# Adding all down-projection biases ahead of a mixture-of-experts loop, through one matmul with the transposed routing weights

## The chip, the cores and the metric

The kernel runs on one core of a Trainium2 chip, in one launch. The metric is the device time in microseconds (us). A core has TensorE (PE; PEld is its weight load), VectorE (DVE), ScalarE (ACT), GpSimd (POOL) and SyncE (SP), which here only issues DMAs. The engines run side by side and wait for each other through semaphores.

## The reference

A small network of two layers over x of shape 4 x 2048 x 256, float32. Each of the four blocks is `x = layernorm(x + block(x))`: a wave-field attention, a gated mixture of attention experts, a state-space block (Mamba), and a mixture-of-experts feed-forward block. The last one is what the change is about. It takes the first 512 tokens and 8 experts, two expert indices per token:

```python
topk_weights = jnp.take_along_axis(routing_weights, router_indices, axis=1)
...
gate_up = _grouped_mm(grouped, gate_up_proj, expert_sorted)
gate_up = gate_up + gate_up_proj_bias[expert_sorted]
inter = _gpt_oss_swiglu(gate_up)
down = _grouped_mm(inter, down_proj, expert_sorted)
down = down + down_proj_bias[expert_sorted]
down = down * topk_weights.reshape(-1)[sort_idx][:, None]
out = jnp.zeros((M, H), x.dtype).at[sorted_pos].add(down)
```

With c[t, e] the routing weight of expert e times how often token t names it, the result for token t is the sum over e of c[t, e] * (inter_e[t] @ down_e + bias_e).

## The kernel before

The program is a chain of blocks on one core; each block ends in a barrier of all engines. `experts` (from line 1565) is the last one. It works densely: each of the 8 experts computes all 512 tokens, and `cnt[:, i, e]` (128 tokens x 4 tiles x 8 experts) weighs what it adds to the tokens `kept`, called `tok` in the function. All of it is float32. The halving in `cnt` (0.5, line 1667) undoes a factor of 2 in `inter`: the kernel computes tanh(y / 2) + 1 in place of twice the sigmoid.

SP issues the DMAs in order: the gate/up biases `gub`, which are scattered 4-byte elements, the down biases `db` (1 partition x 8 x 256), `router_indices`, `routing_weights`, then for each expert its gate/up weights and its down weights (two DMAs, semaphore `el[e]`). The first four count on one semaphore, `ld`.

TensorE transposes the tokens (line 1614, eight transposes), and then for each expert e runs the gate/up block: 8 matmuls of 128x512, 16 records (line 1638), into banks 0 to 3. Behind it comes `down_proj(e - 1)` (lines 1620 to 1629), one expert late: for each of four token tiles i two matmuls (inter stationary, 256 columns moving, line 1627), and a third with one row: `two` (1 x 128, all 2.0) times `db[:, e, :]` (1 x 256), line 1629, which adds twice the bias. Tile i goes to bank 4 + i. After the loop comes `down_proj(7)`.

The waits on TensorE: gate/up of e waits for `el[e]` and for `iu`, the evacuation of gate and up of e - 1. `down_proj(e)` waits for `ir` (`inter` of e is written) and, per tile, for `du` (the bank is collected).

VectorE computes `cnt` (lines 1657 to 1667) when `ld` is full. Then for each expert it evacuates gate (L1680) and up (L1683) with their biases, clips up (L1687), multiplies by the tanh that ScalarE made (L1691), writes `inter` (L1695), and collects expert e - 1: four L1673, kept = bank * cnt + kept. At the end come the statistics, the root on GpSimd, the scaling and one store. GpSimd fills `two` (line 1607).

Of the kernel before, what the change touches and what calls it, by code (L numbers as in the profile page):

```python
# [10 lines left out]
ALU = mybir.AluOpType  # L11
# [3 lines left out]
P = 128  # L15
BATCH, SEQ, D = 4, 2048, 256
# [3 lines left out]
KC = D // P  # L20
# [7 lines left out]
MOE_E, MOE_TOK, MOE_F = 8, 512, 256  # L28
# [949 lines left out]
def layer1(nc, t, out, top, tile, sem, sems, clear, bank, ident, ones, layer_norm, x2_dram, x2T_dram, bc_dram):  # L978
    with ExitStack() as L:
# [63 lines left out]
        with ExitStack() as s:  # L1043
            experts(nc, t, out, s, tile, sem, bank, ident, ones, kept, layer_norm)
# [520 lines left out]
def experts(nc, t, out, s, tile, sem, bank, ident, ones, tok, layer_norm):  # L1565

    MT = MOE_TOK // P
    st = sem("moe_out_stored")
    ln5 = layer_norm("ln5", s, tok, tiles=MT)
    el = [sem(f"expert_loaded{e}") for e in range(MOE_E)]  # L1570
    gup = tile(s, "gup", [P, KC, MOE_E, 2, MOE_F])
    down = tile(s, "down", [P, MOE_F // P, MOE_E, D])
    gub = tile(s, "gub", [P, MOE_E, 2, KC])
    db = tile(s, "db", [1, MOE_E, D])
    two = tile(s, "two", [1, P])
    ri = tile(s, "ri", [P, MT, 2], I32)
    rif = tile(s, "rif", [P, MT, 2])
    rwt = tile(s, "rwt", [P, MT, MOE_E])
    cnt = tile(s, "cnt", [P, MT, MOE_E])
    x3T = tile(s, "x3T", [P, KC, MOE_TOK])  # L1580
    gate = tile(s, "gate", [P, 2, KC, MOE_TOK])
    up = tile(s, "up", [P, 2, KC, MOE_TOK])
    th = tile(s, "moe_th", [P, 2, KC, MOE_TOK])
    inter = tile(s, "inter", [P, 2, KC, MOE_TOK])
    ld, tr, tc = sem("moe_loaded"), sem("x3_tr"), sem("x3_copied")
    gr, gm, gt, iu, ir, dr, du, rt = (sem(n) for n in (
        "gu_ready", "gate_clipped", "gate_tanh", "gu_used", "inter_ready", "down_ready", "down_used", "route_ready"))
    with nc.Block() as block:  # L1588
        @block.sync
        def _(sp):  # L1590
            with nc.allow_non_contiguous_dma(reason="biases, once"):
                sp.dma_start(gub[:, :, :, :].rearrange("p e g k -> p (e g k)"),
                             t["gate_up_bias"].rearrange("(x p) -> p x", p=P)).then_inc(ld, 16)
            sp.dma_start(db[:, :, :], t["down_bias"].rearrange("(o e) d -> o e d", o=1)).then_inc(ld, 16)
            sp.dma_start(ri[:, :, :], t["router_indices"].rearrange("(i p) k -> p i k", p=P)).then_inc(ld, 16)
            sp.dma_start(rwt[:, :, :], t["routing_weights"].rearrange("(i p) e -> p i e", p=P)).then_inc(ld, 16)
            for e in range(MOE_E):
                sp.dma_start(gup[:, :, e, :, :].rearrange("p k g f -> p k (g f)"),
                             t["gate_up"][e].rearrange("(k p) n -> p k n", p=P)).then_inc(el[e], 16)
                sp.dma_start(down[:, :, e, :], t["down"][e].rearrange("(k p) n -> p k n", p=P)).then_inc(el[e], 16)  # L1600
            sp.wait_ge(ln5.done, 1)
            sp.dma_start(out[0, 0:MOE_TOK, :].rearrange("(i p) d -> p i d", p=P), tok[:, 0:MT, :]).then_inc(st, 16)
            sp.wait_ge(st, 16)

        @block.gpsimd
        def _(pool):
            pool.memset(two[:, :], 2.0).then_inc(sem("two_ready"), 1)  # L1607
            ln5.root(pool, 0)

        @block.tensor  # L1610
        def _(pe):
            for k in range(KC):
                for i in range(MT):
                    last = pe.transpose(bank(k)[:, i * P:(i + 1) * P], tok[:, i, k * P:(k + 1) * P], ident[:, :])
            last.then_inc(tr, 1)
            pe.wait_ge(tc, 1)
            pe.wait_ge(ld, 16 * 4)
            pe.wait_ge(sem("two_ready"), 1)

            def down_proj(e):  # L1620
                pe.wait_ge(ir, e + 1)
                for i in range(MT):
                    if e >= 1:
                        pe.wait_ge(du, MT * (e - 1) + i + 1)
                    o = bank(4 + i)[:, 0:D]
                    for k in range(KC):
                        pe.matmul(o, inter[:, e % 2, k, i * P:(i + 1) * P], down[:, k, e, :], start=(k == 0),
                                  stop=False)
                    pe.matmul(o, two[:, :], db[:, e, :], start=False, stop=True).then_inc(dr, 1)

            for e in range(MOE_E):
                pe.wait_ge(el[e], 2 * 16)
                if e >= 1:
                    pe.wait_ge(iu, e)
                for g in range(2):
                    for m in range(KC):
                        for k in range(KC):
                            last = pe.matmul(bank(2 * g + m), gup[:, k, e, g, m * P:(m + 1) * P], x3T[:, k, :],
                                             start=(k == 0), stop=(k == KC - 1))
                last.then_inc(gr, 1)  # L1640
                if e:
                    down_proj(e - 1)
            down_proj(MOE_E - 1)

        @block.scalar
        def _(act):
            act.wait_ge(tr, 1)
            act.activation(x3T[:, :, :], bank(0, 2).rearrange("p (k n) -> p k n", k=KC), ACT.Copy).then_inc(tc, 1)
            for e in range(MOE_E):
                act.wait_ge(gm, e + 1)  # L1650
                act.activation(th[:, e % 2, :, :], gate[:, e % 2, :, :], ACT.Tanh, scale=ALPHA / 2).then_inc(gt, 1)

        @block.vector
        def _(dve):
            dve.wait_ge(ld, 16 * 4)

            dve.tensor_copy(rif[:, :, :], ri[:, :, :])
            dve.drain()
            for e in range(MOE_E):
                dve.tensor_scalar(gate[:, 0, 0, 2 * MT * e:2 * MT * (e + 1)], rif[:, :, :].rearrange("p i k -> p (i k)"),  # L1660
                                  float(e), None, ALU.is_equal)
            dve.drain()
            for e in range(MOE_E):
                dve.tensor_reduce(cnt[:, :, e], gate[:, 0, 0, 2 * MT * e:2 * MT * (e + 1)]
                                  .rearrange("p (i k) -> p i k", k=2), AX.X, ALU.add)
            dve.drain()
            dve.scalar_tensor_tensor(cnt[:, :, :], cnt[:, :, :], 0.5, rwt[:, :, :], ALU.mult, ALU.mult)
            dve.drain()

            def collect(e):  # L1670
                for i in range(MT):
                    dve.wait_ge(dr, MT * e + i + 1)
                    dve.scalar_tensor_tensor(tok[:, i, :], bank(4 + i)[:, 0:D], cnt[:, i, e:e + 1], tok[:, i, :],  # L1673
                                             ALU.mult, ALU.add).then_inc(du, 1)

            for e in range(MOE_E):
                w = e % 2
                dve.wait_ge(gr, e + 1)
                for k in range(KC):
                    op = dve.tensor_scalar(gate[:, w, k, :], bank(k), gub[:, e, 0, k:k + 1], LIMIT, ALU.add, ALU.min)  # L1680
                op.then_inc(gm, 1)
                for k in range(KC):
                    op = dve.tensor_scalar(up[:, w, k, :], bank(2 + k), gub[:, e, 1, k:k + 1], LIMIT, ALU.add,  # L1683
                                           ALU.min)
                op.then_inc(iu, 1)
                dve.drain()
                dve.tensor_scalar(up[:, w, :, :], up[:, w, :, :], -LIMIT, 1.0, ALU.max, ALU.add)  # L1687
                dve.wait_ge(gt, e + 1)
                dve.drain()

                dve.scalar_tensor_tensor(gate[:, w, :, :], th[:, w, :, :], 1.0, gate[:, w, :, :], ALU.add, ALU.mult)  # L1691
                dve.drain()
                if e >= 2:
                    dve.wait_ge(dr, MT * (e - 1))
                dve.tensor_tensor(inter[:, w, :, :], gate[:, w, :, :], up[:, w, :, :], ALU.mult).then_inc(ir, 1)  # L1695
                if e:
                    collect(e - 1)
            collect(MOE_E - 1)
            ln5.statistics(dve, 0)
            ln5.scale(dve, 0)  # L1700
# [59 lines left out]
```

## Time and profile before

| what | value |
|---|---|
| median of 3 runs | 4425.0 us (4423.42 to 4428.85) |
| the profiled execution, its own time | 4430.39 us |
| its span | 4428.6 us |
| mean granted TensorE clock | 0.933 |
| `experts`, from its first transpose to the end | 4298.0 to 4428.6 us |
| TensorE busy over the span | 81% |
| VectorE busy over the span | 72% |

The profile is of one execution; times in it count from the start of its span, and 1.8 us of the execution's own time lie around the span. A clock of 1.00 is 2.4 GHz, 0.50 is 1.2 GHz. A float32 matmul shows as two MATMUL records and two LDWEIGHTS records, a transpose as one. Durations of records overlap, since matmuls are pipelined; their starts show the pace.

### The profile page before, as it was taken

How to read it: one execution, taken by the hardware profiler on the slowest of the kernel's cores; microseconds unless marked ns; L12 is line 12 of the kernel's file. 1: busy time of each engine (PE TensorE's matmuls, PEld its weight loads, DVE VectorE, ACT ScalarE, POOL GpSimd, SP SyncE). 2: the span in 40 equal slices, each digit the busy share in tenths (PEclk: the TensorE clock that was granted, in tenths of full speed). 3: DMA queues.
4: the chain of work that ended last, by engine and by line, in shares of the span. 5: the costliest groups of instructions: out<-in, count | busy, mean ns of one | idle time of the engine just before them, and what ended most of it. 6: DMA issues, size and time to landing. Idle time of an engine off the chain costs nothing. (4 is left out here: it accounts for less than half of the span.)

```text
span 4428.6 us, 39836 instructions
## 1 busy us (share of the span) xinstructions
PE 3598.1 (81%) x13240; PEld 2044.5 (46%) x13296; DVE 3210.6 (72%) x4775; ACT 1439.7 (33%) x2392; POOL 1799.5 (41%) x886
## 2 busy tenths in 40 slices
PE   5899889988998898677778677777777786777769
PEld 2677567756776676532224222224222243222234
DVE  4666456645664575469997679995599976799955
ACT  3222322232223222354432344332444323444310
POOL 1101210121012101209994059990099950499910
PEclk9899989998999899889999899998899998999989
DMA  3000100010001000216663036651066631366630
GB/s 128 1 20 1 58 1 20 1 58 1 19 2 58 1 1 20 92 31 218 215 212 120 26 127 217 214 202 58 12 214 218 209 133 35 115 218 214 208 103 12
DMA packets 156486, 421.86 MB, mean 95 GB/s; under 512 B 21713, under 2 KB 58961, under 8 KB 154465
## 3 DMA queue, kind: packets, MB, share of 16 engines
q1 hardware_dynamic: 156258, 419.03, 27.8%
q8 instruction: 118, 1.93, 0.2%
q14 instruction: 110, 0.90, 0.1%
HBM read 392.20 MB, written 26.78 MB: 95 GB/s over the span
## 5 line engine op out<-in xcount | busy, mean ns | idle before, releaser
L1408 POOL TENSOR_TENSOR hc<-h,c_sb 128x1024 f32<-128x1024 f32 x344 | 806.1, 2354 | 608.9 <-DMA c_sb<-bc_rows 552.5
L1328 PE MATMUL PS<-hc,ident 128*128 128x512 f32 x1376 | 692.4, 627 | 73.2 <-POOL hc L1408 71.6
L1369 ACT ACTIVATE da<-dt,a_neg 128x1024 f32<-128x1024 f32 x384 | 437.7, 1141 | 464.0 <-DVE h L1433 464.0
L1416 DVE TENSOR_TENSOR PS<-dtu,PS 128x1024 f32<-128x1024 f32 x384 | 462.2, 1205 | 13.6 <-PE PS L1303 13.6
L1303 PE MATMUL PS<-bc,pick 128*128 128x512 bf16 x712 | 228.0, 399 | 282.0 <-DVE h L1433 247.1
L1433 DVE TENSOR_TENSOR_SCAN h<-da,kept,PS 128x1024 f32<-128x1024 f32 x192 | 442.0, 2329 | 0.0
L1328 PEld LDWEIGHTS PS<-hc,ident 128*128 128x128 f32 x1376 | 252.8, 195 | 402.7 <-POOL hc L1408 194.2
L1433 DVE TENSOR_TENSOR_SCAN h<-da,PS 128x1024 f32<-128x1024 f32 x192 | 430.3, 2267 | 0.0
L100 POOL TENSOR_TENSOR ln_rstd<-ln_var,eps_pow 128x4 f32<-128x4 f32 x65 | 71.5, 1105 | 841.2 <-DVE ln_var L93 841.2
L1408 POOL TENSOR_TENSOR tok<-h,c_sb 128x1024 f32<-128x1024 f32 x168 | 395.6, 2355 | 25.1 <-issue 14.1
L696 DVE SCALAR_TENSOR_TENSOR acc<-PS,rw,acc 128x192 f32<-128x192 f32 x768 | 283.3, 412 | 135.6 <-PE PS L625 71.3
L1328 PE MATMUL PS<-tok,ident 128*128 128x512 f32 x672 | 326.3, 608 | 44.9 <-POOL tok L1408 44.5
L896 POOL TENSOR_TENSOR mix<-attn,rw 128x1024 f32<-128x1024 f32 x64 | 121.3, 1905 | 516.6 <-POOLq L764 466.3
L1303 PEld LDWEIGHTS PS<-bc,pick 128*128 128x128 bf16 x768 | 58.3, 100 | 550.1 <-DVE h L1433 458.7
L394 PE MATMUL PS<-xT,wqkvg 128*128 128x512 f32 x512 | 233.7, 619 | 57.9 <-issue 27.6
L625 PE MATMUL PS<-wmoh_hi,xhi 128*128 128x512 f32 x768 | 250.4, 407 | 7.9 <-POOL xlo L599 7.9
L625 PE MATMUL PS<-wmoh_hi,xlo 128*128 128x512 f32 x768 | 244.4, 399 | 0.0
L625 PE MATMUL PS<-wmoh_lo,xhi 128*128 128x512 f32 x768 | 244.2, 399 | 0.0
L1106 PE MATMUL PS<-u,w_dt 128*128 128x512 f32 x512 | 231.6, 610 | 12.4 <-DVE dt L1232 12.4
L599 POOL TENSOR_TENSOR xlo<-xT,xhi 128x256 fp32r<-128x256 f32 x64 | 47.3, 743 | 452.2 <-ACT xhi L720 452.2
L1328 PEld LDWEIGHTS PS<-tok,ident 128*128 128x128 f32 x672 | 121.0, 191 | 197.5 <-POOL tok L1408 102.7
L1376 ACT ACTIVATE kept<-h 128x1 f32<-128x1 f32 x256 | 51.9, 203 | 449.0 <-DVE h L1433 449.0
(254 smaller groups left out, 6683.1 us busy)
## 6 DMA issues: line engine op xcount, KB each, us to landing
c_sb<-bc_rows SPq DMA_DIRECT2D x512, 512.0 KB, 4.2
bu<-bc_rows SPq DMA_DIRECT2D x64, 512.0 KB, 5.5
tok<-bc_rows SPq DMA_DIRECT2D x64, 512.0 KB, 5.4
xT<-in_xT SPq DMA_DIRECT2D x5, 2048.0 KB, 7.5
tok<-in_x SPq DMA_DIRECT2D x4, 2048.0 KB, 9.6
x_after_layer<-tok SPq DMA_DIRECT2D x16, 512.0 KB, 2.9
xT_after_layer<-x2T_out SPq DMA_DIRECT2D x16, 512.0 KB, 2.7
x2T<-xT_after_layer SPq DMA_DIRECT2D x16, 512.0 KB, 3.7
```

Source lines behind the costliest of these rows:

```text
L100: pool.tensor_tensor(rstd[:, w], var[:, w], eps_pow[:, w], ALU.pow).then_inc(rstd_ready, 1)
L394: last = pe.matmul(bank(4 * (u % 2) + kind), wqkvg[:, k, m * P:(m + 1) * P], xT[:, k, n * CHUNK:(n + 1) * CHUNK], start=(k == 0), stop=(k ...
L625: last = pe.matmul(bank(j), x[:, i % 2, k, :], wmoh[part][:, k, j * CHUNK:(j + 1) * CHUNK], start=(q == 0), stop=(q == len(passes) - 1))
L696: op = dve.scalar_tensor_tensor(acc[:, i % 2, e % 4, :], expert(e), rw[:, i, e:e + 1], acc[:, i % 2, e % 4, :], ALU.mult, ALU.add)
L896: pool.tensor_tensor(mix[:, i % 2, :, :], attn[:, i, :].unsqueeze(1).broadcast_to([P, EXPERTS, EHD]), rw[:, i, :].unsqueeze(2).broadcast_t ...
L1106: last = pe.matmul(bank(where + j)[0:rows, :], weights(k), u[:, k, n * CHUNK:(n + 1) * CHUNK], start=(k == 0), stop=(k == KI - 1))
L1303: op = pe.matmul(bank(at + j), pick[:, row, :], bc3[:, half * HALF + j * CHUNK:half * HALF + (j + 1) * CHUNK], start=True, stop=True)
L1328: op = pe.matmul(bank(Y + j), ident[:, :], hc_at[v % 3][:, j * CHUNK:(j + 1) * CHUNK], start=False, stop=(n == N - 1))
L1369: act.activation(decay_at(v), dt[:, m, at], ACT.Exp, scale=a_neg[:, n:n + 1]).then_inc(dr, 1)
L1408: pool.tensor_tensor(hc_at[v % 3], h[:, v % 3, :], c_sb[:, v % 3, :], ALU.mult).then_inc(hr, 1)
L1416: dve.tensor_tensor(b_bank(v), dtu[:, m, at], b_bank(v), ALU.mult).then_inc(bd, 1)
L1433: dve.tensor_tensor_scan(h[:, v % 3, :], decay_at(v), bu_at[on_pool.index(v) % 2] if v in on_pool else b_bank(v), first, ALU.mult, ALU.add ...
```

## The change

The one-row matmul with `two` is taken out of `down_proj`, and `two` with it. `db` lies in 8 partitions, one per expert. When `cnt` is written, TensorE transposes its four tiles into bank 2 (8 rows x 512), VectorE copies them to `cntT` with a factor of 2, and TensorE runs one matmul per token tile: `cntT` tile (8 rows) with `db` (8 x 256) into bank 4 + i. VectorE adds the four banks to the tokens and counts on `du`, so that `down_proj(e)` waits for a count that is four higher, expert 0 included. All this stands ahead of the first gate/up block in TensorE's queue, and ahead of the first gate in VectorE's. The transposes of the tokens stay ahead of it, and the additions wait for them (`tr`).

```diff
--- before.py
+++ after.py
@@ -1571,8 +1571,8 @@
     gup = tile(s, "gup", [P, KC, MOE_E, 2, MOE_F])
     down = tile(s, "down", [P, MOE_F // P, MOE_E, D])
     gub = tile(s, "gub", [P, MOE_E, 2, KC])
-    db = tile(s, "db", [1, MOE_E, D])
-    two = tile(s, "two", [1, P])
+    db = tile(s, "db", [MOE_E, D])
+    cntT = tile(s, "cntT", [MOE_E, MT, P])
     ri = tile(s, "ri", [P, MT, 2], I32)
     rif = tile(s, "rif", [P, MT, 2])
     rwt = tile(s, "rwt", [P, MT, MOE_E])
@@ -1582,6 +1582,7 @@
     up = tile(s, "up", [P, 2, KC, MOE_TOK])
     th = tile(s, "moe_th", [P, 2, KC, MOE_TOK])
     inter = tile(s, "inter", [P, 2, KC, MOE_TOK])
+    cr, ct, cc, br = (sem(n) for n in ("weights_ready", "weights_tr", "weights_copied", "bias_ready"))
     ld, tr, tc = sem("moe_loaded"), sem("x3_tr"), sem("x3_copied")
     gr, gm, gt, iu, ir, dr, du, rt = (sem(n) for n in (
         "gu_ready", "gate_clipped", "gate_tanh", "gu_used", "inter_ready", "down_ready", "down_used", "route_ready"))
@@ -1591,7 +1592,7 @@
             with nc.allow_non_contiguous_dma(reason="biases, once"):
                 sp.dma_start(gub[:, :, :, :].rearrange("p e g k -> p (e g k)"),
                              t["gate_up_bias"].rearrange("(x p) -> p x", p=P)).then_inc(ld, 16)
-            sp.dma_start(db[:, :, :], t["down_bias"].rearrange("(o e) d -> o e d", o=1)).then_inc(ld, 16)
+            sp.dma_start(db[:, :], t["down_bias"]).then_inc(ld, 16)
             sp.dma_start(ri[:, :, :], t["router_indices"].rearrange("(i p) k -> p i k", p=P)).then_inc(ld, 16)
             sp.dma_start(rwt[:, :, :], t["routing_weights"].rearrange("(i p) e -> p i e", p=P)).then_inc(ld, 16)
             for e in range(MOE_E):
@@ -1604,7 +1605,6 @@
 
         @block.gpsimd
         def _(pool):
-            pool.memset(two[:, :], 2.0).then_inc(sem("two_ready"), 1)
             ln5.root(pool, 0)
 
         @block.tensor
@@ -1613,20 +1613,27 @@
                 for i in range(MT):
                     last = pe.transpose(bank(k)[:, i * P:(i + 1) * P], tok[:, i, k * P:(k + 1) * P], ident[:, :])
             last.then_inc(tr, 1)
+
+            pe.wait_ge(cr, 1)
+            for i in range(MT):
+                last = pe.transpose(bank(2)[0:MOE_E, i * P:(i + 1) * P], cnt[:, i, :], ident[:, :])
+            last.then_inc(ct, 1)
+            pe.wait_ge(ld, 16 * 4)
+            pe.wait_ge(cc, 1)
+            for i in range(MT):
+                last = pe.matmul(bank(4 + i)[:, 0:D], cntT[:, i, :], db[:, :], start=True, stop=True)
+            last.then_inc(br, 1)
             pe.wait_ge(tc, 1)
-            pe.wait_ge(ld, 16 * 4)
-            pe.wait_ge(sem("two_ready"), 1)
 
             def down_proj(e):
                 pe.wait_ge(ir, e + 1)
                 for i in range(MT):
-                    if e >= 1:
-                        pe.wait_ge(du, MT * (e - 1) + i + 1)
+                    pe.wait_ge(du, MT * e + i + 1)
                     o = bank(4 + i)[:, 0:D]
                     for k in range(KC):
-                        pe.matmul(o, inter[:, e % 2, k, i * P:(i + 1) * P], down[:, k, e, :], start=(k == 0),
-                                  stop=False)
-                    pe.matmul(o, two[:, :], db[:, e, :], start=False, stop=True).then_inc(dr, 1)
+                        last = pe.matmul(o, inter[:, e % 2, k, i * P:(i + 1) * P], down[:, k, e, :], start=(k == 0),
+                                         stop=(k == KC - 1))
+                    last.then_inc(dr, 1)
 
             for e in range(MOE_E):
                 pe.wait_ge(el[e], 2 * 16)
@@ -1664,7 +1671,14 @@
                 dve.tensor_reduce(cnt[:, :, e], gate[:, 0, 0, 2 * MT * e:2 * MT * (e + 1)]
                                   .rearrange("p (i k) -> p i k", k=2), AX.X, ALU.add)
             dve.drain()
-            dve.scalar_tensor_tensor(cnt[:, :, :], cnt[:, :, :], 0.5, rwt[:, :, :], ALU.mult, ALU.mult)
+            dve.scalar_tensor_tensor(cnt[:, :, :], cnt[:, :, :], 0.5, rwt[:, :, :], ALU.mult, ALU.mult).then_inc(cr, 1)
+            dve.wait_ge(ct, 1)
+            dve.tensor_scalar(cntT[:, :, :], bank(2)[0:MOE_E, :].rearrange("p (i n) -> p i n", i=MT), 2.0, None,
+                              ALU.mult).then_inc(cc, 1)
+            dve.wait_ge(br, 1)
+            dve.wait_ge(tr, 1)
+            for i in range(MT):
+                dve.tensor_tensor(tok[:, i, :], tok[:, i, :], bank(4 + i)[:, 0:D], ALU.add).then_inc(du, 1)
             dve.drain()
 
             def collect(e):
```

## Rows read from the trace of the kernel before

**Rows 1.** The page, part 1: busy time, share of the span and instructions.

```profile
PE 3598.1 (81%) x13240; PEld 2044.5 (46%) x13296; DVE 3210.6 (72%) x4775; ACT 1439.7 (33%) x2392; POOL 1799.5 (41%) x886
```

**Rows 2.** Busy time by stretch of `experts`; behind the last engine: PEclk, DMA share, GB/s.

```profile
4298.00:4315.05 17.05, 10.63 (x24) 5.17 (x24) 1.69 (x19) 1.02 (x1) 0.07 (x1) 0.66 0.92 262
4315.05:4325.06 10.01, 7.14 (x17) 3.34 (x18) 5.87 (x8) 1.06 (x1) 0.00 (x0) 1.00 0.54 186
4325.06:4406.70 81.64, 81.64 (x241) 41.51 (x240) 44.65 (x67) 6.34 (x6) 0.00 (x0) 1.00 0.00 1
4406.70:4420.20 13.50, 13.28 (x48) 7.47 (x46) 8.91 (x15) 1.06 (x1) 0.00 (x0) 1.00 0.00 0
4420.20:4428.60 8.40, 0.00 (x0) 0.00 (x0) 3.79 (x14) 0.00 (x0) 1.01 (x1) 0.62 0.18 62
```

**Rows 3.** Groups of instructions, 4292 to 4428.6 us: busy, mean ns, idle before.

```profile
L1638 PE MATMUL PS<-x3T,gup 128*128 128x512 f32 x128 | 58.6, 612 | 9.2 <-DMA down<-in_down 6.3 <-DVE up L1683 2.9
L1629 PE MATMUL PS<-db,two 1*128 1x256 f32 x64 | 22.2, 426 | 0.0
```

**Rows 4.** Timeline of TensorE, one round: start, us, engine, line, operation.

```profile
4338.46 1.03 PE L1627 MATMUL PS<-down,inter 128*128 128x256 f32 x4
...
4343.41 1.13 PE L1627 MATMUL PS<-down,inter 128*128 128x256 f32 x4
4344.48 0.69 PE L1629 MATMUL PS<-db,two 1*128 1x256 f32 x2
4345.10 7.13 PE L1638 MATMUL PS<-x3T,gup 128*128 128x512 f32 x16
4352.07 1.03 PE L1627 MATMUL PS<-down,inter 128*128 128x256 f32 x4
```

**Rows 5.** Timeline of TensorE in the block before, an output projection.

```profile
4266.88 3.72 PE L1460 MATMUL PS<-w_out,dt 128*128 128x256 f32 x16 [0.55 <-DVE tok L1530]
```

**Rows 6.** Timeline of VectorE in one round.

```profile
4352.27 1.41 DVE L1680 TENSOR_SCALAR gate<-PS,gub 128x512 f32<-128x512 f32 x2 [5.92 <-PE PS L1638]
4353.60 1.40 DVE L1683 TENSOR_SCALAR up<-PS,gub 128x512 f32<-128x512 f32 x2
...
4357.17 1.23 DVE L1695 TENSOR_TENSOR inter<-gate,up 128x1024 f32<-128x1024 f32 x1
4358.31 1.65 DVE L1673 SCALAR_TENSOR_TENSOR kept<-PS,cnt,kept 128x256 f32<-128x256 f32 x4
```

**Rows 7.** Timeline of the opening of `experts`, TensorE and VectorE.

```profile
4298.06 1.96 PE L1614 MATMUL PS<-ident,kept 128*128 128x128 f32 x8 [18.05 <-PEq L57]
...
4304.71 0.19 DVE L1667 SCALAR_TENSOR_TENSOR cnt<-cnt,rwt 128x32 f32<-128x32 f32 x1
...
4306.34 8.67 PE L1638 MATMUL PS<-x3T,gup 128*128 128x512 f32 x16 [6.32 <-DMA down<-in_down]
...
4316.37 1.40 DVE L1683 TENSOR_SCALAR up<-PS,gub 128x512 f32<-128x512 f32 x2
...
4317.89 0.30 PEld L1638 LDWEIGHTS PS<-x3T,gup 128*128 128x128 f32 x2 [3.71 <-issue]
4317.92 7.10 PE L1638 MATMUL PS<-x3T,gup 128*128 128x512 f32 x16 [2.91 <-DVE up L1683]
```

**Rows 8.** Timeline of the last `down_proj`, VectorE and TensorE.

```profile
4412.73 1.65 DVE L1673 SCALAR_TENSOR_TENSOR kept<-PS,cnt,kept 128x256 f32<-128x256 f32 x4
4413.36 1.10 PE L1627 MATMUL PS<-down,inter 128*128 128x256 f32 x4 [0.15 <-DVE kept L1673]
```

**Rows 9.** Busy time by short stretches, for the granted clock (PEclk).

```profile
4306.30:4309.50 3.20, 3.16 (x4) 1.51 (x5) 0.00 (x0) 0.00 (x0) 0.00 (x0) 0.50 1.05 378
4309.50:4315.00 5.50, 5.50 (x13) 2.09 (x11) 0.00 (x0) 0.00 (x0) 0.00 (x0) 1.00 1.06 374
4315.10:4317.80 2.70, 0.00 (x0) 0.00 (x0) 2.67 (x4) 1.06 (x1) 0.00 (x0) 1.00 1.07 373
4420.10:4422.10 2.00, 0.04 (x1) 0.00 (x0) 1.83 (x5) 0.00 (x0) 0.00 (x0) 1.00 0.00 0
```

## The prediction, made before the change was run

> **What bounds the kernel now.** I first read the page, then split the last stage, the only one that the diff touches, into stretches. Over the whole span TensorE is busy for 81% [rows 1], but this says little about `experts`, which is the last 130 us. The stretches do [rows 2]: from 4298.0, where its first transposes start, 17.05 us pass until VectorE takes up the first expert's gate; then 10.01 us until the second; then six rounds of an expert in 81.64 us, in which TensorE is busy for 81.64 and VectorE for 44.65; then 13.50 us of tail up to the last matmul. The reader is to see one number: TensorE has no gap at all in the six rounds. What leaves TensorE's queue there shortens the span; what leaves VectorE doesn't. The groups of the same stage say who holds it [rows 3]: the 64 records of L1629, the bias matmuls, carry 22.2 us, beside 58.6 for gate and up. (A float32 matmul leaves two records.)
>
> **A round, by start times.** Record durations overlap, so I take starts [rows 4]. `down_proj` begins at 4338.46 and the next gate/up block at 4345.10: 6.64 us for four token tiles. The last of them takes 1.07 us (4343.41 to 4344.48) for its four L1627 records and 0.62 for the two of L1629, 1.69 together. Gate/up takes 4352.07 - 4345.10 = 6.97. Sum 13.61, and 81.64 / 6 = 13.61.
>
> What would four L1627 records take without the bias matmul between the tiles? The same form (128x256 float32, full 128 rows, new weights for each) runs undivided elsewhere: 16 records of L1460, two token tiles in two banks, in 3.72 us [rows 5]. Taking off the last one's own 0.43 (the mean of L1629's records, as wide [rows 3]) leaves 15 steps in 3.3, or 0.22; half the step of a 512-column record, (6.97 / 16) / 2, is 0.218, and the steady gate/up records of 0.43 make it 0.214. I take 0.214, so 0.86 a tile and 3.42 for four. So a one-row matmul costs 1.69 - 0.86 = 0.83 us, not only its own 0.62: the first records after it step at 0.27 instead of 0.214, as if their weight load weren't hidden. The gate/up block behind it loses about 0.1 too (6.97 against 16 x 0.43 = 6.87 or so).
>
> Rule against row: the Trainium skill, "TensorE: Matmul & The Clock Gate", section "Why this matters for your kernels", says that a matmul on few rows takes as long as one on all 128. By it a bias matmul is 2 x 0.214 = 0.43 us and no more, and the loop's saving would be half of mine. The rows show 0.62 for it and 0.2 more on its neighbours.
>
> **Term 1, the six rounds.** New round: 6.87 + 3.42 = 10.29 us against 13.61, so 3.32 saved, times 6: **19.9 us**. It needs that nothing else becomes the bound. On VectorE the chain of a round [rows 6] is gate from 4352.27, up done 4355.00 (2.73 later), `inter` done 4358.40 (6.13 later), the four collects done 4359.96 (7.69 later). All of it is under 10.29, so the collects of expert e-2 are done before `down_proj(e-1)` needs their banks, and `inter` likewise. The close one is `iu`: gate/up of e+1 may start when `up` is evacuated, 2.73 + 0.12 us after the gate begins (0.12: 4317.77 to the load at 4317.89, and the matmul at 4317.92 [rows 7]), that is at 2.9; TensorE gets there 0.2 before the gate plus 3.42, at 3.2. Margin 0.3. If the cover is gone the price is small: with no `down_proj` at all between, a round takes 10.01 us [rows 2], so this cycle alone can't be the bound. The extra `du` wait of expert 0 is met by four additions, 1.65 us by the four collects of the same shape [rows 8], done well before the first gate is due.
>
> **Term 2, the tail.** The last `down_proj` starts at 4413.36, and what releases it is not TensorE but the collect of expert 6 on VectorE (first of the four that start at 4412.73) [rows 8]. So shortening `down_proj(6)` gives nothing; TensorE just waits longer there, from 3.2 to 6.6 us after the last gate. What counts is `down_proj(7)` alone: four tiles at 0.86 in place of 1.69, **3.3 us**. VectorE follows, as a collect is 0.48. The statistics, root, scaling and store behind it are unchanged.
>
> **Term 3, the opening.** Before, gate/up of expert 0 starts at 4306.34, when its weights land [rows 7]. Now TensorE's queue holds, ahead of it, a wait for `cnt`, four transposes, a wait for VectorE's copy, and four matmuls; gate/up 0 and through it everything is queued behind them. Step by step from the rows: `cnt` done 4304.90; semaphore 0.12; four transposes, by 1.96 us for eight, 1.1: 4306.1; the copy of 8x512 out of PSUM, by one L1683 (0.7), 4306.9; semaphore; four matmuls of 256 columns = eight records. The granted clock is 0.50 there (1.2 GHz) [rows 9], where a 512-column record takes about 0.86, so a 256-column one 0.43: eight take 3.4, 4310.4. Hence gate/up 0 starts about 4.1 us late. At the full clock (2.4 GHz) the eight would take 1.7.
>
> Part of this is given back by the clock. Gate/up 0 took 8.67 us against 7.10 for the next one [rows 7], because its first 3.2 us ran at 0.50 [rows 9]. If the bias matmuls warm TensorE as gate/up did, the clock rises 3.2 us after 4307.0, at 4310.2, gate/up 0 takes 7.1 and the first gate comes at 4317.5: 2.5 us late. If they don't count and the rise comes 3.2 us after 4310.4, it takes 8.67: 4319.1, 4.1 us late. Bounds: 2.0 if the clock rises at 4309.5 as before; 5.4 if the rise comes only 5.9 us into gate/up 0. No row shows eight-row matmuls alone on a cold clock; I take **-3.4**. The four additions (1.65 us) and the drain lie beside gate/up 0. The bias load keeps its 8 KB and its place in SP's queue; only its rows differ (eight of 1 KB for one of 8). The removed fill of `two` (0.19 us on GpSimd) waited for nobody. Both are zero.
>
> **Term 4, the clock in the tail.** TensorE gets a new idle stretch of 3.4 us before `down_proj(7)`. A stop of 2.9 us, from 4315.0, left the clock at 1.00 [rows 9], but in the 8.4 us after the last matmul it averages 0.62 [rows 2], and it is full until 4422.1 [rows 9]: it fell after 2.0 us of idle time. So it can fall here. Bounds 0 and -3.4 (all four tiles at half the clock). As work before and behind the gap is dense and a fall may come late or be made good midway, I take **-1.2**. The Trainium skill, same page and section, warns against idle gaps between bursts of matmuls because the clock falls in them; the trace agrees, and this is where it speaks against the change.
>
> **Sum.** 19.9 + 3.3 - 3.4 - 1.2 = 18.6 us off the profiled execution's 4430.39 gives 4411.8. That execution lies 5.4 above the median of 4425.0 (runs 4423.4 to 4428.9), so the median should be 4425.0 - 18.6 = **4406.4 us**, -0.42%.
>
> **Rivals.** (a) *The clock takes its full price at both ends*: -5.4 and -3.4 leave 14.4 us, 4410.6. For it: the clock is at 0.50 when the stage opens. Against it: both in one execution. I count it within the forecast's range, which is 4403 to 4411.
> (b) *A one-row matmul costs only its 256 columns*, and the slow step of the other four has another cause, such as the change of bank or the increment at the tile's end. Then 0.43 is saved for each of 28 tiles, 12.0 us, less 4.6: 7.4, so 4417.6. For it: nothing in the loop shows four records without the bias neighbours. Against it: L1460 changes bank and increments as well, at 0.22.
> (c) *VectorE's evacuation or the collects become the bound*: a wait of a further 0.5 to 1 us in each round, if semaphores take more than I read: 3 to 6 us less, 4409 to 4412.
> (d) *Slower*: TensorE's clock doesn't recover. If the small matmuls and waits left it at 0.50 into the loop, each cold round costs 10.3 us more. The loop's gain, less the start, is 19.8, so it decides from about two cold rounds on; four cold rounds give 4425 - 18.6 + 41 = 4447. Against it: dense gate/up work raised the clock within 3.2 us before, and that work is the same.
> (e) *Nothing moves*: only if TensorE weren't the bound, and it has no gap in 81.64 us.
>
> **How the numbers follow.** Forecast with (a) 0.82, (c) 0.08, (b) 0.05, (d) 0.02, and 0.03 for a mishap in the opening that I don't see, ending near no change. Bounds of terms 3 and 4 give 4403.7 to 4410.6; the spread of the runs adds 2 below and 2 above, and (c) reaches 4412: range 4401 to 4413. 0.2% of the median, about what can be told from no change, is 8.9 us. Faster by more than it: forecast, (c), and half of (b) with a little of the rest, 0.93; within it 0.05; slower 0.02.
>
> **What would show it.** In the changed profile: gate-to-gate 10.3 us in the rounds, TensorE still without a gap; 16 L1627 records in a row in about 3.5 us; the first gate at 4317 to 4320 against 4315.05, with L1638's first block starting near 4310.4; `down_proj(7)` released by a collect, with the last tile 0.86 or, where the clock fell, up to 1.7 us behind the one before. The prediction is wrong if the rounds show TensorE waiting for `up` (L1683's successor), or if four L1627 records still take 1.06.

## The result, and the profile after

The changed kernel takes 4414.51 us (median of 12 runs, 4407.62 to 4419.78); the kernel before, in the same comparison, 4426.18 (12 runs, 4419.97 to 4433.25). The ratio is 0.9972, 95% interval 0.9963 to 0.9981: 0.28% faster, by 8 to 16 us. In a second comparison it was 0.9974, 0.9964 to 0.9984. The direction was forecast; the size was not: 18.6 us were predicted, 11.7 is the difference of the medians, and 4414.5 lies 1.5 above the predicted range and 8.1 above the forecast of 4406.4. Of these 8.1, 1.2 are the kernel before, whose median over twelve runs lies that much above the one over three that the forecast started from.

The profiled execution took 4409.85 us with a span of 4408.1. The last stage is best compared by itself, from its first transposes to the end of the span. First the busy time by stretch of the changed kernel, cut at the same events as [rows 2]: first transposes, first gate, second gate, last gate, last collect. A gate here is VectorE taking up an expert's gate. (PEclk is the first column behind the engines.)

```profile
4291.62:4314.12 22.50, 16.55 (x36) 8.41 (x36) 3.77 (x24) 1.02 (x1) 0.00 (x0) 0.60 0.94 280
4314.12:4325.63 11.51, 8.64 (x17) 3.98 (x18) 5.87 (x7) 1.06 (x1) 0.00 (x0) 0.85 0.01 3
4325.63:4387.55 61.92, 61.92 (x193) 36.48 (x192) 44.65 (x66) 6.34 (x6) 0.00 (x0) 1.00 0.00 1
4387.55:4399.63 12.08, 8.79 (x32) 6.80 (x30) 8.89 (x14) 1.06 (x1) 0.00 (x0) 0.86 0.00 0
4399.63:4408.10 8.47, 0.00 (x0) 0.00 (x0) 3.82 (x14) 0.00 (x0) 1.01 (x1) 0.64 0.17 62
```

Against [rows 2]:

| stretch | before | after | difference |
|---|---|---|---|
| first transposes to first gate | 16.99 | 22.50 | +5.51 |
| first gate to second gate | 10.01 | 11.51 | +1.50 |
| six rounds | 81.64 | 61.92 | -19.72 |
| last gate to last collect | 13.48 | 12.08 | -1.40 |
| last collect to end of the span | 8.4 | 8.5 | 0 |
| all | 130.5 | 116.5 | -14.1 |

(Before: first transposes 4298.06, first gate 4315.05, last gate 4406.70, last collect 4420.18.)

The rounds gave what they should. The reader is to see PEclk: it is 1.00 in the rounds and lower in each of the other stretches, also in the second, where it was 1.00 before. The timeline of TensorE names the pieces, to be read beside [rows 4] and [rows 7]:

```profile
4291.62 1.96 PE L1614 MATMUL PS<-ident,kept 128*128 128x128 f32 x8 [18.03 <-PEq L57]
4298.62 1.01 PE L1619 MATMUL PS<-ident,cnt 128*8 128x128 f32 x4 [5.04 <-DVE cnt L1674]
4300.50 3.75 PE L1624 MATMUL PS<-db,cntT 8*128 8x256 f32 x8 [0.86 <-DVE cntT L1676]
4304.18 9.90 PE L1645 MATMUL PS<-x3T,gup 128*128 128x512 f32 x16
4316.99 8.61 PE L1645 MATMUL PS<-x3T,gup 128*128 128x512 f32 x16 [2.91 <-DVE up L1697]
4325.43 3.62 PE L1634 MATMUL PS<-down,inter 128*128 128x256 f32 x16
4328.88 7.03 PE L1645 MATMUL PS<-x3T,gup 128*128 128x512 f32 x16
4335.75 3.62 PE L1634 MATMUL PS<-down,inter 128*128 128x256 f32 x16
...
4394.22 5.38 PE L1634 MATMUL PS<-down,inter 128*128 128x256 f32 x16 [3.25 <-DVE kept L1687]
```

A `down_proj` block is now 16 records in one run, 3.45 us from start to start (4325.43 to 4328.88), and a round 10.32 (4325.43 to 4335.75). Gate/up 0 starts 12.56 us after the first transposes instead of 8.28, and takes 9.90 instead of 8.67. Gate/up 1 takes 8.61 instead of 7.10, and the last `down_proj` 5.38, where the 16 records of a round take 3.62. Where the clock stood in these pieces:

```profile
4300.50:4304.18 3.68, 3.68 (x9) 2.44 (x9) 0.00 (x0) 0.00 (x0) 0.00 (x0) 0.50 1.03 354
4304.18:4309.70 5.52, 5.52 (x8) 2.42 (x8) 1.41 (x4) 0.00 (x0) 0.00 (x0) 0.50 1.06 380
4309.90:4314.00 4.10, 4.10 (x10) 1.52 (x8) 0.00 (x0) 0.00 (x0) 0.00 (x0) 1.00 1.06 371
4314.10:4316.60 2.50, 0.00 (x0) 0.00 (x0) 2.48 (x4) 1.04 (x1) 0.00 (x0) 1.00 0.05 16
4316.70:4320.00 3.30, 3.01 (x4) 1.49 (x5) 3.06 (x4) 0.00 (x0) 0.00 (x0) 0.50 0.00 0
4394.20:4395.10 0.90, 0.89 (x4) 0.82 (x5) 0.90 (x3) 0.00 (x0) 0.00 (x0) 1.00 0.00 0
4395.20:4398.50 3.30, 3.30 (x9) 2.68 (x8) 1.01 (x3) 0.00 (x0) 0.00 (x0) 0.50 0.00 0
4398.60:4401.90 3.30, 0.99 (x5) 0.54 (x3) 2.59 (x9) 0.00 (x0) 0.00 (x0) 1.00 0.00 0
```

TensorE has no gap from 4300.50 on, yet its clock stays at 0.50 (1.2 GHz) until about 4309.8, 5.6 us into gate/up 0. Before, it rose 3.2 us into gate/up 0 [rows 9]. Then comes the stop of 2.9 us that the kernel before has too, and in it, at 4316.6, a fall that the profile before didn't have. A second fall comes at 4395.1: not in the new idle time of the tail (3.25 us) but 0.9 us behind its end, in the last `down_proj`.

### The profile page after: what moved, and what is told of

Its sections match the earlier page's. It is cut to its first block and busy times, and to the rows that moved or that the text cites. A ratio compares the mean times of both kernels' runs of the same rounds, so it can differ in the third digit from the quotient of the medians.

```text
span 4408.1 us, 39738 instructions
## 1 busy us (share of the span) xinstructions
PE 3573.8 (81%) x13188; PEld 2040.0 (46%) x13244; DVE 3214.2 (73%) x4780; ACT 1438.9 (33%) x2392; POOL 1798.7 (41%) x885
## 5 line engine op out<-in xcount | busy, mean ns | idle before, releaser
L1416 DVE TENSOR_TENSOR PS<-dtu,PS 128x1024 f32<-128x1024 f32 x384 | 462.2, 1205 | 12.4 <-PE PS L1303 12.4
L1106 PE MATMUL PS<-u,w_dt 128*128 128x512 f32 x512 | 230.6, 608 | 12.4 <-DVE dt L1232 12.4
```

The lines of the kernel that those rows point to most:

```text
L1106: last = pe.matmul(bank(where + j)[0:rows, :], weights(k), u[:, k, n * CHUNK:(n + 1) * CHUNK], start=(k == 0), stop=(k == KI - 1))
L1416: dve.tensor_tensor(b_bank(v), dtu[:, m, at], b_bank(v), ALU.mult).then_inc(bd, 1)
```

## The experiments

Two theories stood at the start. *Clock*: everything that is missing against the prediction is TensorE's clock, which the new eight-row matmuls don't raise. *Fixed cost*: the rival, that the work added ahead of gate/up 0, or something in other blocks, costs more by itself. Stages, each from the start of the first transposes to the end of its span, each from one profile (the first profiles gave 130.5 and 116.5):

| kernel | first transposes | end of span | stage |
|---|---|---|---|
| before, second profile | 4294.31 | 4424.9 | 130.6 |
| changed, second profile | 4297.51 | 4413.9 | 116.4 |
| without bias work | 4299.67 | 4409.0 | 109.3 |
| bias matmuls late | 4300.31 | 4409.5 | 109.2 |
| late, seven fillers | 4300.64 | 4408.0 | 107.4 |
| late, five fillers | 4300.71 | 4407.3 | 106.6 |
| changed, 128-row bias matmuls | 4295.79 | 4408.9 | 113.1 |
| changed, tail filler | 4294.20 | 4409.0 | 114.8 |
| before, 128-row bias matmuls | 4299.55 | 4422.9 | 123.4 |

### Both kernels again

No edit.

> The kernel before, unchanged, for a second profile. Theory (the changed kernel's shortfall is TensorE's clock, not the order of work): the fixed parts repeat to 0.1 us (first transposes to gate/up 0: 8.3 us; six rounds: 81.6 us), and what differs from the first profile lies where TensorE's clock changes: gate/up 0 takes 7.1 to 9.9 us, and gate/up 1, behind the stop of 2.9 us, 7.1 or 8.6 us. Rival (the change itself makes gate/up 0 and 1 slower): 8.67 and 7.10 us again, as in the first profile.

> The changed kernel, unchanged, for a second profile and five more rounds of times. Theory (clock): from the first transposes to gate/up 0 12.5 us again, six rounds 61.9 us again, but gate/up 0, gate/up 1 and the last down projection take other times than 9.90, 8.61 and 5.38 us, each within what the two levels of the clock allow (7.1 to 10.3, 7.1 to 8.7, 3.6 to 5.6). Rival (fixed cost of the change): the same three numbers to 0.1 us. The median should be 12 to 18 us under before's.

The kernel before took 8.56 us for gate/up 0 and 7.10 for gate/up 1, against 8.67 and 7.10. The changed one:

```profile
4309.94 9.96 PE L1645 MATMUL PS<-x3T,gup 128*128 128x512 f32 x16
4322.81 8.64 PE L1645 MATMUL PS<-x3T,gup 128*128 128x512 f32 x16 [2.91 <-DVE up L1697]
```

9.96 and 8.64, against 9.90 and 8.61, and its last `down_proj` again 5.38. So what I had put on record as the clock theory's mark, that these numbers would differ from one execution to the next, is wrong: they repeat to 0.1 us, in two profiles of each kernel. By that mark the rival would have won; what decides for the clock are the runs further down. The stages repeat too, 130.6 and 116.4. What does not repeat is the part ahead of the stage: in profiles in which that code is the same, the first transposes start anywhere from 4291.4 to 4300.7. That is as large as the differences that are to be measured, so I take the spread of the timed runs to come from there. It goes with the clock: of the 20 timed runs of the kernel before in this comparison, the six shortest (4420.96 to 4423.17 us) have a mean granted clock of 0.935 or 0.936, the four longest (4434.78 to 4436.73) 0.932 or 0.933. The stage in one profile tells more here than several timed runs.

### Without the bias work

```diff
-            pe.wait_ge(cr, 1)
-            for i in range(MT):
-                last = pe.transpose(bank(2)[0:MOE_E, ...], cnt[:, i, :], ident[:, :])
...
-                last = pe.matmul(bank(4 + i)[:, 0:D], cntT[:, i, :], db[:, :], start=True, stop=True)
...
-            dve.tensor_scalar(cntT[:, :, :], ...).then_inc(cc, 1)
...
-                dve.tensor_tensor(tok[:, i, :], tok[:, i, :], bank(4 + i)[:, 0:D], ALU.add).then_inc(du, 1)
```

> The changed kernel without any work on the down biases: no transposes of the weights, no copy, no bias matmuls, no additions, so the output lacks the bias terms. Theory: gate/up 0 starts 8.3 us after the first transposes, as in the kernel before, rounds stay at 10.3 us; so against the changed kernel it is shorter by the 4.3 us of the late start and by what the clock adds, 4 to 6 us in the mean. Rival (part of the shortfall lies in the rounds or ahead of the stage): the gain over the changed kernel is under 2 us.

```profile
4299.67 1.96 PE L1614 MATMUL PS<-ident,kept 128*128 128x128 f32 x8 [18.06 <-PEq L57]
4307.79 8.73 PE L1637 MATMUL PS<-x3T,gup 128*128 128x512 f32 x16 [6.16 <-DMA down<-in_down]
4319.43 7.11 PE L1637 MATMUL PS<-x3T,gup 128*128 128x512 f32 x16 [2.91 <-DVE up L1683]
4326.37 3.62 PE L1626 MATMUL PS<-down,inter 128*128 128x256 f32 x16
```

Gate/up 0 starts at 8.12 us and takes 8.73, gate/up 1 takes 7.11: the stage is 109.3, 7.1 less than the changed kernel's. That is more than the 4 to 6 that I gave the sum, and it splits into 4.3 of late start (12.4 to 8.1), 1.2 in gate/up 0 and 1.5 in gate/up 1. The rounds are unchanged (10.3) and the last `down_proj` takes 5.38 also here. So the bias work costs 7.1 us where it stands, of which 2.7 are clock; the rival "in the rounds or elsewhere" falls. Timed: 0.9957 of before (0.9945 to 0.9970). That this loss is clock is so far read from the profiles; the next runs change the clock and little else.

### Eight rows against 128 on a low clock

The added lines, behind the changed kernel's last scaling:

```diff
+            pe.wait_ge(ln5.done, 1)
+            for _ in range(32):
+                pe.matmul(bank(0)[:, 0:D], cntT[:, 0, :], db[:, :], start=True, stop=True)
+            for _ in range(32):
+                pe.matmul(bank(1)[:, 0:D], inter[:, 0, 0, 0:P], down[:, 0, 0, :], start=True, stop=True)
```

> The changed kernel with a probe behind its last scaling, when TensorE has been idle for over 4 us and its clock is low: 32 matmuls of 8 rows x 256 columns, then 32 of 128 rows x 256 columns, results unused. Theory (eight-row matmuls do not raise TensorE's clock): the first 32 all run at the clock 0.50, 64 records at 0.43 us, 27 us, and the clock rises only 3 to 6 us into the 128-row ones. Rival (they raise it as 128-row matmuls do): the clock rises 3 to 6 us into the first 32, which then take 15 to 17 us.

Timeline of the probe, then the clock in three stretches of it:

```profile
4404.72 27.67 PE L1653 MATMUL PS<-db,cntT 8*128 8x256 f32 x64 [5.28 <-DVE kept L106]
4432.32 15.83 PE L1655 MATMUL PS<-down,inter 128*128 128x256 f32 x64
```

```profile
4404.80:4432.30 27.50, 27.50 (x64) 21.00 (x64) 0.00 (x0) 0.00 (x0) 0.00 (x0) 0.50 0.06 20
4432.40:4435.80 3.40, 3.40 (x8) 2.77 (x9) 0.00 (x0) 0.00 (x0) 0.00 (x0) 0.50 0.00 0
4436.00:4448.10 12.10, 12.10 (x57) 10.35 (x55) 0.00 (x0) 0.00 (x0) 0.00 (x0) 1.00 0.00 0
```

64 records of eight rows keep TensorE busy for 27.7 us and the clock never leaves 0.50. The same columns with 128 rows raise it 3.6 us or so after they start. This decides the question that the prediction had left open between its two starting points. Where between 8 and 128 rows the clock begins to rise, no run shows.

The same inside the kernel: `db` and `cntT` with 128 partitions, 120 of them zero, in the same place. The load of `db` waits for the fill with zeros and moves behind the routing loads.

```diff
-    db = tile(s, "db", [MOE_E, D])
-    cntT = tile(s, "cntT", [MOE_E, MT, P])
+    db = tile(s, "db", [P, D])
+    cntT = tile(s, "cntT", [P, MT, P])
...
+            pool.memset(db[:, :], 0.0)
+            pool.memset(cntT[:, :, :], 0.0).then_inc(sem("rows_zero"), 1)
```

> The changed kernel with its four bias matmuls over all 128 rows (120 of them zeros), in the same place. Theory (eight-row matmuls do not raise the clock, 128-row ones do): the four matmuls still take 3.75 us at the low clock, but the clock rises within 6 us of their start instead of 9.3 us, so gate/up 0 takes about 8.2 us instead of 9.9 and the first gate comes 1.7 us earlier. Rival (the row count is nothing to the clock): 9.9 us again.

```profile
4304.64 3.75 PE L1627 MATMUL PS<-db,cntT 128*128 128x256 f32 x8 [0.86 <-DVE cntT L1680]
4308.19 8.19 PE L1648 MATMUL PS<-x3T,gup 128*128 128x512 f32 x16
4319.29 7.10 PE L1648 MATMUL PS<-x3T,gup 128*128 128x512 f32 x16 [2.91 <-DVE up L1701]
```

The four matmuls still take 3.75 us and start at the same distance from the first transposes (8.85 us, 8.88 in the changed kernel), but the clock rises at 14.8 us instead of 18.2. Gate/up 0 takes 8.19 instead of 9.9, as expected, and gate/up 1 took 7.10, which I had not expected: the stop of 2.9 us, now 1.9 us earlier, didn't lower the clock. The stage is 3.3 us shorter for multiplying 120 rows of zeros.

### One row among 128 in the kernel before

```diff
-    db = tile(s, "db", [1, MOE_E, D])
-    two = tile(s, "two", [1, P])
+    db = tile(s, "db", [P, MOE_E, D])
+    two = tile(s, "two", [P, P])
```

with zeros in the 127 other rows.

> The kernel before with its bias matmul over all 128 rows (127 of them zeros in both operands) in place of one row; same columns, same count. Theory (the neighbours of a one-row matmul lose time because of the change in rows): a token tile takes 6 equal records, 1.28 us instead of 1.69, so a round 12.0 instead of 13.6. Rival (a third matmul per tile, its bank or its increment makes the slow steps): 1.69 and 13.6 again.

```profile
4299.55 1.96 PE L1618 MATMUL PS<-ident,kept 128*128 128x128 f32 x8 [18.04 <-PEq L57]
4308.29 10.13 PE L1642 MATMUL PS<-x3T,gup 128*128 128x512 f32 x16 [6.78 <-DMA down<-in_down]
4321.33 8.74 PE L1642 MATMUL PS<-x3T,gup 128*128 128x512 f32 x16 [2.91 <-DVE up L1687]
4329.91 1.03 PE L1631 MATMUL PS<-down,inter 128*128 128x256 f32 x4
4330.77 0.59 PE L1633 MATMUL PS<-db,two 128*128 128x256 f32 x2
4331.20 1.03 PE L1631 MATMUL PS<-down,inter 128*128 128x256 f32 x4
4332.07 0.59 PE L1633 MATMUL PS<-db,two 128*128 128x256 f32 x2
...
4335.09 7.03 PE L1642 MATMUL PS<-x3T,gup 128*128 128x512 f32 x16
4341.95 1.03 PE L1631 MATMUL PS<-down,inter 128*128 128x256 f32 x4
```

A tile takes 1.29 us (4329.91 to 4331.20), six equal steps of 0.215, against 1.69 in [rows 4]; a round 12.04 (4329.91 to 4341.95) against 13.61. Of the 0.83 us that a one-row matmul cost, 0.43 is what the same columns take with 128 rows, and 0.40 goes with the one row between blocks of 128. The third matmul, its bank and its increment are all still there, so rival (b) falls, as it had with the rounds. That it is the change of rows, and not few rows as such, is likely but not shown for one row: eight records of eight rows in a row take 1.99 us at the full clock (L1647 in the run after this one), and eight of 128 rows take 1.99 as well (L1460 in the changed kernel's profile).

The first three lines show something that nobody had asked for. TensorE's order of work is that of the kernel before, and no matmul with few rows stands ahead of gate/up 0, which only starts 0.46 us later, since its weights land later. Yet gate/up 0 takes 10.13 us instead of 8.67 and gate/up 1 8.74 instead of 7.10, as in the changed kernel; the opening gives back 3.6 of the 9.4 us that the six rounds save, and the stage is 123.4. Here is TensorE in five kernels, in us from the first transposes, with the moments of the clock read in steps of 0.1 us:

| kernel | 128-row matmuls start (transposes aside) | clock rises | stop | clock falls |
|---|---|---|---|---|
| without bias work | 8.12 | 11.4 | 16.9 to 19.8 | no |
| before | 8.28 | 11.5 | 17.0 to 19.9 | no |
| before, 128-row bias matmuls | 8.74 | 14.9 | 18.9 to 21.8 | 21.7 |
| changed, 128-row bias matmuls | 8.85 | 14.8 | 20.6 to 23.5 | no |
| changed | 12.56 | 18.2 | 22.5 to 25.4 | 25.0 |

The rise does not follow the start of the work at a fixed distance: it comes at one of a few moments that different kernels share, and half a microsecond of delay can move it to the next. So a late rise and a fall in the stop need no eight-row matmuls. What the eight rows do in the changed kernel is shown by the probe and by the pair of changed kernels, in which the bias matmuls start together and only the full rows bring the earlier rise. Why the clock changes at these moments, no run shows.

### The bias matmuls behind gate/up 0

```diff
                 last.then_inc(gr, 1)
+                if e == 0:
+                    pe.wait_ge(cc, 1)
+                    for i in range(MT):
+                        last = pe.matmul(bank(4 + i)[:, 0:D], cntT[:, i, :], db[:, :], start=True, stop=True)
+                    last.then_inc(br, 1)
```

The additions move behind `inter` of expert 0, and the transposes write bank 7 instead of 2.

> The changed kernel with the four bias matmuls moved behind gate/up 0 on TensorE, into the stop in which it waits for up of expert 0 (2.9 us), and the four additions moved behind inter of expert 0 on VectorE; the transposes of the weights stay ahead, in the wait for the first weights. Theory (the price of the change is its place ahead of gate/up 0): gate/up 0 starts 8.3 us after the first transposes and takes 8.6, gate/up 1 takes 7.1, rounds of 10.3; the stage from first transposes to end takes 109.4 us against 116.4, as without any bias work. Against the kernel before: 21 us or 0.48% faster. Rival (the bias work costs its 4 us wherever it stands): 113 us.

```profile
4300.31 1.96 PE L1614 MATMUL PS<-ident,kept 128*128 128x128 f32 x8 [18.05 <-PEq L57]
4307.21 1.02 PE L1619 MATMUL PS<-ident,cnt 128*8 128x128 f32 x4 [4.94 <-DVE cnt L1675]
4308.16 8.87 PE L1641 MATMUL PS<-x3T,gup 128*128 128x512 f32 x16
4316.96 1.99 PE L1647 MATMUL PS<-db,cntT 8*128 8x256 f32 x8
4319.94 7.10 PE L1641 MATMUL PS<-x3T,gup 128*128 128x512 f32 x16 [0.99 <-DVE up L1694]
```

The transposes fit in the wait for the first weights, the eight records take 1.99 us at the full clock in the place where TensorE idled, and gate/up 1 follows at the same distance from the gate (2.87 us). The stage is 109.2, the same as with no bias work at all (109.3). Timed: 0.9960 of before (0.9946 to 0.9974), five runs, 4412.01 us against 4429.95.

### Fillers for the clock

Matmuls of 128 rows x 512 columns whose result nobody reads. First in the tail alone:

```diff
+            pe.wait_ge(gm, MOE_E)
+            for _ in range(3):
+                pe.matmul(bank(0), ident[:, :], x3T[:, 0, :], start=True, stop=True)
             down_proj(MOE_E - 1)
```

> The changed kernel with three matmuls of 128 rows x 512 columns, results unused, in TensorE's idle time ahead of the last down projection. Theory (the tail's shortfall is the clock that falls in that idle time): the clock stays at 1.00, the 16 records of the last down projection take 3.6 us instead of 5.38, the stage 114.6 us instead of 116.4. Rival (the last down projection is slow for another reason, such as its waits for the collects): 5.4 and 116.4 again.

```profile
4393.40 2.74 PE L1652 MATMUL PS<-x3T,ident 128*128 128x512 f32 x6
4396.81 3.69 PE L1634 MATMUL PS<-down,inter 128*128 128x256 f32 x16 [0.67 <-DVE kept L1690]
```

The last `down_proj` takes 3.69 instead of 5.38, the clock is 1.00 throughout it, and the stage takes 114.8: the tail's loss was the clock. This run has one profile and no timed runs beside it. Then together with the late bias matmuls, and with fillers behind the first transposes (seven, then five) and one behind the bias matmuls:

> The same, and matmuls whose results nobody uses (128 rows x 512 columns) where TensorE would idle: seven behind the first transposes, one behind the bias matmuls, three ahead of the last down projection. Theory (clock): the clock is at 1.00 when gate/up 0 starts, at about 8.6 us, and it takes 7.1 instead of 8.6 (-1.3 in all), and the last down projection takes 3.6 instead of 5.4 (-1.8); the stage takes about 106.4 us. Rival (fillers only get in the way; the clock is not what costs): 109.4 or more.

> The version with late bias matmuls and fillers, with five instead of seven fillers behind the first transposes, since the seven ended at 9.1 us and held up gate/up 0 until 9.6. Theory: the clock still rises at about 4.5 us, gate/up 0 starts at about 8.3 and the stage takes 106.1 us instead of 107.4, 24 us less than before's 130.5 (0.55%). Rival (with fewer fillers the clock falls back before gate/up 0): 107.7 or more.

```profile
4302.40 7.53 PE L1617 MATMUL PS<-kept,ident 128*128 128x512 f32 x14
4310.20 7.03 PE L1643 MATMUL PS<-x3T,gup 128*128 128x512 f32 x16
```

```profile
4302.46 5.82 PE L1617 MATMUL PS<-kept,ident 128*128 128x512 f32 x10
4308.11 0.60 PE L1621 MATMUL PS<-ident,cnt 128*8 128x128 f32 x4
4309.44 7.11 PE L1643 MATMUL PS<-x3T,gup 128*128 128x512 f32 x16 [0.73 <-DMA down<-in_down]
4319.46 7.11 PE L1643 MATMUL PS<-x3T,gup 128*128 128x512 f32 x16
```

With seven, gate/up 0 ran at the full clock but started at 9.56 us, 0.9 later than I had expected, so the stage was 107.4, not 106.4. With five it started at 8.73, when the weights were there (released by the DMA of the first down weights), and the stage took 106.6 (8.3 and 106.1 were expected), 9.8 less than the changed kernel's and 23.9 less than before's. The clock rose 4.5 us after the first transposes in both. The filler behind the bias matmuls bought nothing that shows: gate/up 1 took 7.10 without it too. Timed, five runs each: 0.9949 (0.9936 to 0.9963) for seven and 0.9940 (0.9926 to 0.9954) for five fillers. By the stage the latter is the fastest version found (4407.24 us against 4429.68); the timed intervals of the two overlap.

## Why the prediction was right and wrong

*Term 1, the six rounds (19.9 us).* Right: 19.72. The 0.214 step from the output projection and the gate/up records held (3.45 us for sixteen records, 3.42 predicted), the one-row matmul cost what I said, and the Trainium skill's rule about few rows ("TensorE: Matmul & The Clock Gate", "Why this matters for your kernels"), by which the saving would have been half, gives what the same matmul took here with all 128 rows (0.43); the one-row matmul cost 0.83, and that section is silent about the other 0.40. The margin of 0.3 us at `iu` held: in the rounds TensorE has no gap.

*Terms 2 and 4, the tail (3.3 - 1.2 = 2.1).* 1.40 came. The release by the collect was right: the last `down_proj` starts 6.67 us after the last gate (before 6.66). The clock's price, the term of -1.2, came out at -1.9, and 1.7 of it come back with the filler. The mechanism was right and the size lay between my bounds; the term was mis-sized by 0.7.

*Term 3, the opening (-3.4).* Here the prediction failed. Its first half was right: I had gate/up 0 start 4.1 us late, it came 4.28 late. The second half was "part of this is given back by the clock". Nothing was given back: the first gate came 5.51 late, just beyond my bound of 5.4. The step that failed is the choice of -3.4, between "the bias matmuls warm TensorE as gate/up did" and "they don't count". The probe shows that eight-row matmuls don't raise the clock at all. And the assumption beneath "they don't count", that the rise then comes 3.2 us into gate/up 0 as before, was too good as well: it came after 5.6. The 3.2 us was a reading of one kernel, not a constant: in the kernel before with 128-row bias matmuls it is 6.1. Also the 5.9 us behind my bound rested on no row.

*What no term held (-1.5).* I had the stop of 2.9 us between gate/up 0 and gate/up 1 as unchanged, as the row showed a clock of 1.00 across it [rows 9]. A row of one profile was the reason for putting it at nothing, and that reason did not hold. In the changed kernel, with the same stop, the clock fell at 4316.6 and gate/up 1 took 8.61. The stop was already there; only the moment at which it comes had moved. In the changed kernel with 128-row bias matmuls it moved again and the clock stayed up; in the kernel before with 128-row bias matmuls it moved too, and the clock fell.

*Sum.* 19.72 + 1.40 - 5.51 - 1.50 = 14.1 us in the stage, against 18.6. Of the 4.5 that are missing, 2.1 are in the opening, 1.5 at the stop, 0.7 in the tail and 0.2 in the rounds; all but some 0.4 of it (the rounds, and the start of gate/up 0 that came 0.2 later than I had it) is TensorE's clock. The stage's 14.1 lies in the interval of the timed comparison (8 to 16). That the medians differ by 11.7 only, 2.4 less, stays open. The parts ahead of the stage, which the change doesn't touch, scatter by several us; but in all six timed comparisons the medians differ by less than the stages do, by 1.5 to 3.5 us, so it may not be scatter alone.

*The rivals.* (a), both clock prices in full, is what happened in the opening; it gave 14.4 us for the stage, and I had it as the edge of the forecast, not as a case with its own weight. That 14.1 came so near to it is luck: (a) missed the stop (1.5) and had 1.5 too much in the tail (3.4 against 1.9). (c) and (d) did not occur. The case "faster by more than 8.9 us", at 0.93, came, with 11.7.

## What to carry to other kernels

A matmul with one row is not cheap when it stands between full ones: here 0.83 us for 256 float32 columns at the full clock, 0.43 with its rows filled up with zeros. Collecting such matmuls into one with more rows pays, but its place matters as much: put it where TensorE waits anyway (the stage came out 7 us shorter in this case), not ahead of the first full block. Where a change moves work around a stop of TensorE, or makes one longer, price the clock at the full loss on every block behind a stop, also behind those that were harmless in the profile before: a start 0.46 us later was enough to lose 1.5 us in one block and 1.6 in the next.

## What the runs showed of the hardware that I had not expected

Eight-row matmuls, back to back for 27.7 us, left the granted clock at 0.50, although the profile shows TensorE busy throughout. The moments at which the clock changes repeat to 0.1 us relative to the stage between executions of one kernel, so they can be read from one profile. They do not move smoothly with the work: in twelve profiles of ten kernels the rise in the opening came at 4.5, 11.4 to 11.5, 14.8 to 14.9 or 18.2 to 18.3 us after the first transposes and nowhere else. A delay of 0.46 us moved it from the second of these to the third, and the same stop of 2.9 us lowered the clock or not by where it lay. And three idle-time matmuls, whose results nobody reads, took 1.7 us off the last `down_proj`.
